# First layer: the decay scan as a matrix product during the transposition of y, and VectorE's statistics folded into the coefficients

**Trace summary.** One profiled execution on the slowest core, in us unless ns is written; L12 is line 12 of the kernel. 1 busy time (PEld: TensorE's weight loads), 2 busy tenths in 40 slices (PEclk: granted clock), 3 DMA queues, 4 the chain that ended last, 5 costly groups with the idle time before them and its releaser, 6 DMA issues.

```text
span 1748.1 us, 24541 instructions; the slowest of 8 cores (1744.1 to 1748.1 us)
## 1 busy us (share of the span) xinstructions
PE 1573.4 (90%) x8511; PEld 774.0 (44%) x8656; DVE 879.9 (50%) x1627; ACT 723.6 (41%) x1116; POOL 244.9 (14%) x214
## 2 busy tenths in 40 slices
PE   3788888944999999999998999999999999699997
PEld 1344444413544444455544444444444444544443
DVE  4799998786212236665434533742224566421122
ACT  5799998378241124443333312421111224614220
POOL 3233323652010013000000000000010000200002
PEclk7899999975999999999999999999999999699998
DMA  9877877684667859910101011573376001596456
GB/s 272 236 260 254 269 240 222 113 135 154 99 105 107 126 125 197 232 29 1 49 1 37 13 49 49 86 123 57 56 117 105 25 26 41 145 217 96 61 84 97
DMA packets 71687, 205.78 MB, mean 118 GB/s; under 512 B 4304, under 2 KB 6432, under 8 KB 71568
## 3 DMA queue, kind: packets, MB, share of 16 engines
q0 software_dynamic: 40464, 93.84, 33.7%
q1 hardware_dynamic: 31104, 110.38, 19.2%
HBM read 229.10 MB, written 33.82 MB: 150 GB/s over the span
## 4 chain that ended last, share of the span: by engine, by line
PE 72%; DVE 8%; DMA 7%; issue 5%; DVEq 4%; POOL 2%; ACT 2%; ACTq 0%; another core or an unknown queue 0%; SPq 0%; POOLq 0%
PE v_h1ps L1260 13%; PE v_h2ps L1277 11%; PE mlp_a L2110 6%; PE mlp_a L2127 6%; PE mlp_a L2142 3%; PE ab_bank L1810 3%; PE ab_bank L1757 3%; PE ab_bank L1803 3%; PE mlp_r L2142 3%; PE ab_bank L1746 3%; DVEq L665 3%; PE ab_bank L1880 2%; DVE scr_v L660 2%; PE ab_bank L1858 2%; DMA wq<-aWq 2%
## 5 line engine op out<-in xcount | busy, mean ns | idle before, releaser
L1260 PE MATMUL v_h1ps<-m_sel_fm,m_w 128*128 128x512 bf16 (+1 forms) x1132 | 227.0, 359 | 4.0 <-DVE m_sel_fm L1114 1.9
L1277 PE MATMUL v_h2ps<-m_w,m_h1q 128*128 128x512 bf16 x1004 | 221.6, 379 | 1.1
L1175 ACT ACTIVATE m_h1q<-v_h1ps,fb_s 128x512 bf16<-128x512 f32 (+1 forms) x144 | 92.0, 640 | 295.8 <-PE v_h1ps L1260 295.7
L1132 DVE SCALAR_TENSOR_TENSOR m_acc<-v_h2ps,w_sel,m_acc 128x512 f32<-128x512 f32 x96 | 71.9, 750 | 246.8 <-PE v_h2ps L1277 218.0
L576 PE MATMUL yps<-ring,wsum 128*32 128x512 f32 (+1 forms) x512 | 147.8, 613 | 26.6 <-POOL wsum L452 26.6
L1260 PEld LDWEIGHTS v_h1ps<-m_sel_fm,m_w 128*128 128x128 bf16 x1152 | 113.6, 99 | 112.9 <-issue 3.9
L660 DVE SCALAR_TENSOR_TENSOR scr_v<-ring,wvs_bc 128x1024 bf16<-128x1024 f32 x128 | 157.2, 1255 | 8.0 <-DMA ring<-x_all 5.1
L1277 PEld LDWEIGHTS v_h2ps<-m_w,m_h1q 128*128 128x128 bf16 x1024 | 100.0, 98 | 120.4
L2078 ACT ACTIVATE gate_prod<-mlp_a 128x512 bf16<-128x512 f32 x64 | 38.2, 597 | 257.2 <-PE mlp_a L2110 257.0
L523 ACT ACTIVATE scr_s<-ring,a_mv 128x1024 bf16<-128x1024 f32 x112 | 127.1, 1141 | 0.0
L517 ACT ACTIVATE scr_s<-ring 128x1024 bf16<-128x1024 f32 x112 | 116.8, 1048 | 16.3 <-DMA ring<-x_all 16.3
(11 more groups left out here) (337 smaller groups left out, 2331.1 us busy)
## 6 DMA issues: line engine op xcount, KB each, us to landing
ring<-x_all SPq DMA_DIRECT2D x64, 1024.0 KB, 10.6
m_w<-fW POOLq DMA_DIRECT2D x15, 2048.0 KB, 18.3
sel_dram<-m_xn SPq DMA_DIRECT2D x32, 264.0 KB, 2.3
y_dram<-x_tok SPq DMA_DIRECT2D x4, 2048.0 KB, 25.4
x_tok<-y_dram SPq DMA_DIRECT2D x16, 512.0 KB, 6.7
x_tok<-y_dram POOLq DMA_DIRECT2D x16, 512.0 KB, 6.2
out<-x_tok SPq DMA_DIRECT2D x4, 2048.0 KB, 30.6
x_tok<-x_all POOLq DMA_DIRECT2D x14, 512.0 KB, 5.5
```

The lines of the kernel that those rows point to most:

```text
L1132: v.scalar_tensor_tensor(out=a_, in0=h2ps[m % 4][:, :], scalar=w_sel[:, rt:rt + 1], in1=a_, op0=ALU.mult, op1=ALU.add).then_inc(sem(V + 'h ...
L1175: s.activation(out=h1q[:, ft * D + r0:ft * D + r0 + w], in_=h1ps[n % 4][:, 0:w], func=AF.Gelu_apprx_tanh, bias=fb1_s[:, q * 8 + ft:q * 8 + ...
L1260: ii = t.matmul(h1ps[n % 4][:, 0:w], lhsT=w1[:, dt * D + ft * P:dt * D + (ft + 1) * P], rhs=sel_fm[:, dt * D + r0:dt * D + r0 + w], start= ...
L1277: ii = t.matmul(h2ps[m % 4][:, :], lhsT=h1q[:, ff * D + rt * P:ff * D + (rt + 1) * P], rhs=w2[:, ff * D + h * 512:ff * D + (h + 1) * 512], ...
```

**Old kernel.**

| | us |
|---|---|
| median of 3 runs | 1750.01 (1749.52 to 1751.09) |
| the profiled execution, its own time | 1749.92 |
| its span on the slowest core, on which the profile is read | 1748.1 |
| VectorE busy, 229 to 295 us (66 us of the y stage) | 60.66 |
| ScalarE busy, the same stretch | 64.63 |
| TensorE busy, the same stretch | 56.38 |
| GpSimd busy, the same stretch | 22.31 |
| TensorE busy, 328 to 371 us (43 us of the K stage) | 38.26 |
| GpSimd busy, the same stretch | 36.17 |

**Reference program.**

```python
def attn_a(x, Wq, Wk, Wv):            # x is already layer-normed; GAMMA = 0.96875
    Q = einsum('bti,id->btd', x, Wq)
    K = einsum('bti,id->btd', x, Wk)
    V = einsum('bti,id->btd', x, Wv)
    m = einsum('btd,bt->td', K, V.sum(axis=-1))
    def step(s, mt):
        s_new = gamma * s + mt
        return (s_new, s_new)
    _, states = lax.scan(step, zeros((D,)), m[1:])
    S = concatenate([states[:1], states], axis=0)
    S = S.reshape(-1, T).T
    return S[None, :, :] * Q

x = x + attn_a(layernorm(x), Wq, Wk, Wv)     # then the routed FFN, attention b, the routed FFN again
```

**Change tried.** The decay over the tokens is linear, so it may be applied to y before Wk. The transposition of y by a bf16 identity becomes a float32 product with a 128x128 matrix of powers of GAMMA (scan_m; scan_first for the first step), which transposes and scans one block at once. What earlier blocks carry in is kept as one value for each feature (carry), which GpSimd multiplies with the powers of GAMMA into a full tile (spread); VectorE adds it when it evicts. In the K stage the scan and GpSimd's products go; VectorE multiplies the PSUM result with Q itself. y has one PSUM buffer instead of two. In whole groups the mean's weighted sum is taken by VectorE with an accumulated output, not by TensorE. The scaling of VectorE's own statistics moves from an operation of its own into the operations that add the epsilon. The scan matrices lie in a part of x_tok that the last Q tile overwrites, so the last two evictions of Q wait for y.

```diff
+def build_scan_consts():
+    t = np.arange(P)
+    lag = t[None, :] - t[:, None]
+    m = np.where(lag >= 0, GAMMA ** np.maximum(lag, 0), 0.0)
+    first = m.copy()
+    first[0, :] = 0.0
+    first[1, 0] = 1.0
+    return {'scan_m': m.astype(np.float32), 'scan_first': first.astype(np.float32),
+            'scan_pow': np.tile(GAMMA ** (t + 1.0), (P, 1)).astype(np.float32)}
...
+        mean4 = yag[:, 24:26]
+        scan_m, scan_first, scan_pow = (x_tok[:, (NT - 1) * D + k * P:(NT - 1) * D + (k + 1) * P] for k in range(3))
+        y_tail = y_fm.bitcast(F32)[:, :].rearrange('p (dt t) -> p dt t', dt=ND)[:, :, T // 2 - P:T // 2]
+        y_last = at_kib('y_last', (P, D), F32, 72)[:, :].rearrange('p (dt t) -> p dt t', dt=ND)
+        carry = [yag[:, 8 * k:8 * k + 8] for k in (1, 2)]
+        spread_home = [x_tok[:, (NT - 2) * D:(NT - 1) * D], at_kib('spread_last', (P, D), F32, 76)[:, :]]
...
-        yps = [es_ps.enter_context(nc.psum_tensor(f'yps{i}', [P, D], F32)) for i in range(2)]
+        yps = es_ps.enter_context(nc.psum_tensor('yps', [P, D], F32))
+        turn = es_ps.enter_context(nc.psum_tensor('own_turn', [P, D], BF16))
+        mps_sum = es_ps.enter_context(nc.psum_tensor('mean_sum', [P, 512], F32))
         qps = es_ps.enter_context(nc.psum_tensor('qps', [P, D], F32))
-        turn = es_ps.enter_context(nc.psum_tensor('turn', [P, D], BF16))
-        mps_sum = es_ps.enter_context(nc.psum_tensor('mean_sum', [P, 512], F32))
+        ysc = es_ps.enter_context(nc.psum_tensor('ysc', [P, D], F32))
...
+            def spread(tt):
+                g.wait_ge(sem('a_yev'), at('a_yev', tt))
+                g.tensor_tensor(out=spread_of(tt), in0=scan_pow.unsqueeze(1).to_broadcast([P, ND, P]),
+                                in1=carry[(tt - 1) % 2].unsqueeze(2).to_broadcast([P, ND, P]), op=ALU.mult).then_inc(sem('a_spread'), 1)
...
+                if gi % 2 == 0 and tt >= 2:
+                    spread(tt - 1)
...
+            spread(NT - 1)
...
-            def state_product(c, side):
-                tt = c + side * (NT // 2)
-                sc = s_fm[:, (c % 2) * T:(c % 2 + 1) * T]
-                g.tensor_tensor(out=x_tok[:, tt * D:(tt + 1) * D], in0=x_tok[:, tt * D:(tt + 1) * D],
-                                in1=sc[:, side::2], op=ALU.mult).then_inc(sem('a_prod'), 1)
...
-            for c in range(ND - 1):
-                g.wait_ge(sem('a_scan'), at('a_scan', 2 * c + 2))
-                for side in range(2):
-                    if c + side >= 2:
-                        g.wait_ge(sem('a_dots'), at('a_dots', 2 * (c - 1) + side))
-                    state_product(c, side)
-                    add_x(2 * c + side)
+            for i in range(2 * (ND - 1)):
+                add_x(i)
...
+            s.wait_ge(sem('a_yev'), at('a_yev', NT - 1))
             q_evict(NT - 2)
+            s.wait_ge(sem('a_yev'), at('a_yev', NT))
             q_evict(NT - 1)
...
             def y_rows(gi):
                 tt, g = gi // 2, gi % 2
-                if g == 0 and tt >= 2:
-                    t.wait_ge(sem('a_ysum'), at('a_ysum', tt - 1))
+                if g == 0 and tt >= 1:
+                    t.wait_ge(sem('a_ysum'), at('a_ysum', tt))
                 t.wait_ge(sem('a_diag'), at('a_diag', gi + 1))
                 for h in range(2):
                     for j in range(4):
-                        t.matmul(yps[tt % 2][lanes_of(gi, j), h * 512:(h + 1) * 512], lhsT=wsum_of(gi, j),
+                        ii = t.matmul(yps[lanes_of(gi, j), h * 512:(h + 1) * 512], lhsT=wsum_of(gi, j),
                                  rhs=x_tile(tile_of(gi, j))[:, h * 512:(h + 1) * 512], start=(g == 0 and j == 0), stop=(g == 1))
-                for j in range(4):
-                    n = tile_of(gi, j)
-                    ii = t.matmul(mps_sum[lanes_of(gi, j), tt % 2:tt % 2 + 1], lhsT=wsum_of(gi, j),
-                                  rhs=mv[:, 2 * n:2 * n + 1], start=(g == 0 and j == 0), stop=(g == 1))
+                if g == 1:
+                    for j in range(4):
+                        n = tile_of(gi, j)
+                        ii = t.matmul(mps_sum[lanes_of(gi, j), tt % 2:tt % 2 + 1], lhsT=wsum_of(gi, j),
+                                      rhs=mv[:, 2 * n:2 * n + 1], start=True, stop=True)
                 ii.then_inc(sem('a_ymm'), 1)
...
-            def y_transpose(tt):
+            def y_scan(tt):
                 t.wait_ge(sem('a_ysum'), at('a_ysum', tt + 1))
-                t.wait_ge(sem('a_ownev'), at('a_ownev', tt + 1))
+                if tt >= 1:
+                    t.wait_ge(sem('a_yev'), at('a_yev', tt))
+                m = scan_first if tt == 0 else scan_m
                 for dt in range(ND):
-                    ii = t.transpose(out=turn[:, dt * P:(dt + 1) * P], in_=y16[:, dt * P:(dt + 1) * P],
-                                     identity=cS['ident16'][:, :])
+                    ii = t.matmul(ysc[:, dt * P:(dt + 1) * P], lhsT=y32_of(tt)[:, dt, :], rhs=m, start=True, stop=True)
                 ii.then_inc(sem('a_ytr'), 1)
...
-                n0 = tile_of(gi, js[0])
-                v.tensor_tensor(out=mv[:, 2 * n0:2 * n0 + 2 * len(js)], in0=mv[:, 2 * n0:2 * n0 + 2 * len(js)],
-                                in1=cS['bn_scale'][:, 0:2 * len(js)], op=ALU.mult)
-                v.drain()
 
             def coefs(gi):
                 c0 = 4 * gi
                 v.wait_ge(sem('a_act'), at('a_act', act_done(gi)))
-                v.tensor_scalar(out=inv4[:, 0:4], in0=mv[:, 2 * c0 + 1:2 * c0 + 8:2], scalar1=D * 1e-05, scalar2=None, op0=ALU.add)
+                k = len(bn_tiles(gi))
+                v.tensor_scalar(out=inv4[:, k:4], in0=mv[:, 2 * (c0 + k) + 1:2 * c0 + 8:2], scalar1=D * 1e-05, scalar2=None, op0=ALU.add)
+                if k:
+                    v.tensor_scalar(out=inv4[:, 0:k], in0=mv[:, 2 * c0 + 1:2 * (c0 + k):2], scalar1=float(D), scalar2=D * 1e-05,
+                                    op0=ALU.mult, op1=ALU.add)
+                    v.tensor_scalar(out=mv[:, 2 * c0:2 * (c0 + k):2], in0=mv[:, 2 * c0:2 * (c0 + k):2], scalar1=-1.0, scalar2=None, op0=ALU.mult)
                 v.drain()
                 v.reciprocal(out=inv8[:, c0:c0 + 4], in_=inv4[:, 0:4])
                 v.drain()
                 v.tensor_tensor(out=coef[:, c0:c0 + 4], in0=dotw[:, c0:c0 + 4], in1=inv8[:, c0:c0 + 4],
                                 op=ALU.mult).then_inc(sem('a_coef'), 1)
+                if gi % 2 == 0:
+                    v.drain()
+                    v.scalar_tensor_tensor(out=inv4[:, 0:4], in0=coef[:, c0:c0 + 4], scalar=1.0, in1=mv[:, 2 * c0:2 * c0 + 7:2],
+                                           op0=ALU.mult, op1=ALU.mult, accum_out=mean4[:, gi // 2 % 2:gi // 2 % 2 + 1])
+                    v.drain()
 
             def own_evict(tt):
                 v.wait_ge(sem('a_owntr'), at('a_owntr', tt + 1))
...
                 v.wait_ge(sem('a_ymm'), at('a_ymm', 2 * tt + 2))
                 if tt >= 1:
                     v.wait_ge(sem('a_ytr'), at('a_ytr', tt))
-                v.tensor_scalar(out=y16[:, :], in0=yps[tt % 2][:, :], scalar1=mps_sum[:, tt % 2:tt % 2 + 1], scalar2=None,
-                                op0=ALU.add).then_inc(sem('a_ysum'), 1)
+                v.tensor_scalar(out=y32_of(tt), in0=yps[:, :].rearrange('p (dt t) -> p dt t', dt=ND), scalar1=mps_sum[:, tt % 2:tt % 2 + 1], scalar2=mean4[:, tt % 2:tt % 2 + 1],
+                                op0=ALU.add, op1=ALU.add).then_inc(sem('a_ysum'), 1)
 
             def y_evict(tt):
                 v.wait_ge(sem('a_ytr'), at('a_ytr', tt + 1))
-                try3 = turn[:, :].rearrange('p (dt t) -> p dt t', dt=ND)
+                ysc3 = ysc[:, :].rearrange('p (dt t) -> p dt t', dt=ND)
                 if tt == 0:
-                    v.tensor_copy(y_fm3[:, :, 0:1], try3[:, :, 1:2])
-                    v.tensor_copy(y_fm3[:, :, 1:P], try3[:, :, 1:P]).then_inc(sem('a_yev'), 1)
+                    v.tensor_copy(carry[0], ysc3[:, :, P - 1])
+                    v.tensor_copy(y_fm3[:, :, 0:P], ysc3).then_inc(sem('a_yev'), 1)
                 else:
-                    v.tensor_copy(y_fm3[:, :, tt * P:(tt + 1) * P], try3).then_inc(sem('a_yev'), 1)
+                    old, new = carry[(tt - 1) % 2], carry[tt % 2]
+                    v.scalar_tensor_tensor(out=new, in0=old, scalar=GAMMA ** P, in1=ysc3[:, :, P - 1], op0=ALU.mult, op1=ALU.add)
+                    v.wait_ge(sem('a_spread'), at('a_spread', tt))
+                    v.tensor_tensor(out=y_fm3[:, :, tt * P:(tt + 1) * P], in0=ysc3, in1=spread_of(tt), op=ALU.add).then_inc(sem('a_yev'), 1)
 
             v.wait_ge(sem('ld_c'), at('ld_c', total('ld_c')))
             v.drain()
...
             own_evict(NT - 1)
             y_finish(NT - 1)
             y_evict(NT - 1)
-            v.memset(decay[:, 0:2], 0.0)
-            v.memset(decay[:, 2:HT + 2], GAMMA)
-            v.drain()
-
             def router_dot(i):
                 c, side = divmod(i, 2)
```

(89 more changed lines are left out.)

**Effect.** The kernel now needs 1.8% more time.

| | before | after |
|---|---|---|
| median, us | 1750.55 | 1782.03 (1783.11 with a fourth execution, left out below) |
| ratio to before | | 1.0181, 95% interval 1.0167 to 1.0195 |
| profiled execution: span of the slowest core | 1748.1 | 1779.5 |
| a regular step of the y stage | 16.45 | 19.01 |
| first K product, median of 8 cores | 309.4 | 347.3 |

The changed kernel is 31.5 us slower. One execution of it, of 1967.26 us, and one of a later run, of 1932.32 us, fell in a slower state of the chip and are left out of all differences and ratios. The last three rows place the loss: the y stage ends 37.9 us later, the K stage gives back 7.4 us, so about 30.5 of the 31.5 us are there when the statistics end, and what follows hardly changes.

What follows compares the result with a forecast made beforehand. VectorE was taken to set the first layer's y stage: 14 steps cost +20 us, the K stage gives back 9, so 11 us slower, shaded to +9 for cheaper prices: 1759 us, range 1748 to 1769.

Steps and rivals of the forecast that it cites:

- VectorE's round sets the y stage: First layer's y stage: VectorE hardly idles in a 16.45 us step, so its gains or losses count about 14 times.
- TensorE's dearer scan product: y stage: TensorE's costlier scan was claimed to fit in its idle time, adding nothing.
- The wait for the spread: y stage: VectorE reaches the eviction near 251.3, GpSimd's spread ends about 252.5; a wait of about 1.1 us.
- VectorE's own operations: y stage: VectorE's operations gained and lost in a step, together +0.4 us.
- The removed scaling: y stage: VectorE loses the 0.63 us scaling with its drain; the next dot started 0.77 us after it.
- the eviction: y stage: VectorE's 0.69 us bf16 copy becomes an addition from float32 PSUM, sized by y_finish's 1.29 us: +0.6 us.
- the mean's sum: y stage: VectorE takes the whole tile's mean with two drains, about 0.4 us a step.
- the odd group: y stage: VectorE gains two short operations in an odd group, about 0.15 us.
- A step grows by 1.4 us: y stage: VectorE's dearer operations and its wait lengthen a step by some 1.4 us, 14 steps by 20 us.
- The K stage gives 8 to 9 us: K stage: scans and GpSimd's products go, VectorE multiplies from PSUM, the last tiles finish near 377: 8 to 9 us gained.
- Shading the sum: Whole kernel: 11 us slower at most of the prices, taken as +9 for a cheaper spread and cheaper small operations.
- the two terms: y stage step: the wait, about 1.1 us, and the net of VectorE's gained and lost operations, +0.4 us.

Runs made afterwards that it cites:

- the early spread: Changed kernel with the spread one group earlier in GpSimd's queue, behind the odd group's narrow wsum, where GpSimd sat idle; 1774.56 us, ratio 1.0132.

**Why the prediction was right in direction and too small.**

The main cause of the outcome is GpSimd's new product, the spread of the carry over a 128x1024 tile, once in each step of the y stage. VectorE's eviction waits 1.54 us for it. With that product cut to one column (the carry is then left out in the others) and all else of the change in place the kernel took 1763.15 us beside 1751.78 us of the kernel before, an excess of 11.4 us against the change's 31.5 us. In that kernel the first K product comes 19.6 us later than before: about 12 us are VectorE's own dearer work (0.95 us in each of 13 regular steps), 1.6 us the one regular step in which the product was left whole, and some 6 us lie at the two ends of the y stage; the K stage then gives back 7.4 us.

- **VectorE's round sets the y stage, so what a step gains counts 14 times.** Right. The step went from 16.45 to 19.01 us and stayed near there through the whole stage. In a regular step TensorE's dearer scan product did fit in its idle time, as forecast: in a run with the spread moved to GpSimd's idle time, TensorE was given a further 0.8 us of work a step and VectorE 0.47 us less, and the kernel got 8.4 us faster still.
- **The wait for the spread, sized at 1.1 us a step.** Right mechanism, mis-sized: it measured 1.6 us. The forecast let GpSimd's ownln take 2.61 us and the spread 2.1 to 2.6; they took 3.10 and 2.86. Neither is arithmetic. ownln ends 0.98 us after VectorE's second dot in both kernels, and the mean's sum had moved that dot back by 0.49 us against it. And with no dot beside it the last spread of the same kernel took 1.90 us, as its own row shows:

```profile
339.30 1.90 POOL L472 TENSOR_TENSOR spread_last<-x_tok,yst_ag 128x1024 f32<-128x1024 f32 x1
```

- **VectorE's own operations, sized at +0.4 us a step.** This is the step that failed: they measured +0.95 us. The removed scaling was booked as a gain of 0.77 us. It is 0.71 us between its neighbours, but the dot behind it, which had started 0.15 us after the end of GpSimd's ownln and now starts 0.55 us before it, went from 1.23 to 1.62 us, so 0.31 us is left. With the scaling put back alone the step was 19.17 us, not 19.01, so removing it was worth 0.16 us. The scaling of two numbers had taken 0.63 us before only because it stood behind ownln, and it ended with it (250.16 and 250.15); the time was GpSimd's, and whoever came next inherited it. In the first step of the kernel before, where the scaling came before ownln, it took 0.16 us:

```profile
41.79 0.16 DVE L674 TENSOR_TENSOR a_mv<-a_mv,cs_bn_scale 128x2 f32<-128x2 f32 x1
42.06 2.24 POOL L462 TENSOR_SCALAR ownln<-ring,a_mv,a_orst 128x1024 bf16<-128x1024 f32 x1 [0.20 <-POOL a_orst L456]
```

Of the other terms the eviction (+0.53 for a forecast 0.6), the mean's sum (+0.47 for 0.4) and the odd group (+0.11 for 0.15) were sized well; the carry (0.1) and y_finish (1.35 us, was 1.29) had been left out.
- **A step grows by 1.4 us, 14 steps by 20 us.** It grew by 2.55 us. From the third ownln to the last, 13 steps apart, the time went from 215.1 to 248.1 us, +33.0, and the whole y stage ended 37.9 us later.
- **The K stage gives 8 to 9 us.** It gave 7.4 us by the medians of the eight cores. VectorE multiplies straight from PSUM as forecast, and TensorE stays without stops, but the end was thought too early: the last products wait in VectorE's queue behind a router product, which starts 7.75 us after the issue of the DMA that brings its x; the median of these DMAs is 7.0 us, and was 5.5 before.
- **Shading the sum from 11 to 9 us.** The prices were taken to be upper bounds. They were durations from a schedule without a spread, in which GpSimd and VectorE already took turns, so they were no bounds at all.

What the two terms had in common was missing from the sum: VectorE's dots and GpSimd's operations do not run at once. With the spread moved to a slot in which GpSimd had been idle for 5 us, the eviction waited no more, but one of VectorE's dots took 2.01 us, not 1.22, and the kernel still took 1774.6 us. When the spread started just before a dot (the run with the scaling put back), it took 1.89 us and the dot 2.79. When the dot came first, the spread took 2.86 and the dot 1.62, which it owed to ownln. In all three cases the dot ended 1.07 to 1.09 us after the GpSimd operation before it had ended (the spread, the spread, ownln). The Trainium skill says this in "SBUF — State Buffer", section "SBUF: two separate sides": the two engines share a pair of ports which is locked for a whole instruction, on VectorE's side by one in a two-port mode or by one with two SBUF inputs where GpSimd's reads SBUF, and the loser blocks. The runs agree: the dot (ring and wvs_bc, both in SBUF) is the instruction that stretches, while the copy of the own tile, whose input is in PSUM, took 0.69 us with the early spread running beside it as it did before the change with GpSimd idle, and y_finish 1.35 us whether GpSimd worked beside it or not. The eviction, with one input in PSUM, is no test, as nothing of GpSimd's ran beside it. One thing does not follow from whoever comes first: the second dot behind y_finish began 0.90 us after ownln and still took 1.22 us, and it was ownln that waited.

Not settled: about 1 us of the loss appears after the first layer's statistics, and 4.9 us (37.9 less 33.0) at the two ends of the y stage; neither was tried by itself. Of the latter 1.3 us lie between the last y_finish and the first K product (3.6 us before, 4.9 after, medians of the cores), where the scan product of the last step takes 1.95 us and the transpositions took 0.61. The early spread gained 8.7 us where 0.8 us in each of 14 steps would be 11. That the step of 17.41 us without the full spread is longer than the 16.45 us of before by VectorE's own work is read from the pieces of a step; only the mean's sum and the scaling were put back by runs.

**What to carry to other kernels.**

Before moving elementwise work to an idle GpSimd, ask what VectorE does in the same microseconds: beside VectorE operations that read two SBUF tiles, GpSimd's time was taken from VectorE in both places of the queue where it was put. A short operation with a long duration (two numbers in 0.63 us) is a wait in disguise, and removing it can hand the wait to its neighbour. And where one engine's in-order round sets a stage, count every small operation and every wait once per step before counting what a later stage saves: here 7 us saved once stood against 2.55 us lost 14 times.

**What the runs showed of the hardware.**

- GpSimd's 128x1024 float32 product with two broadcast inputs took 1.90 us with no dot beside it and 2.86 us when a dot had come first; ownln took 1.19 us once with no dot beside it (near the start of the kernel with the early spread), and 2.61 or 3.10 us in regular steps, where it began during one dot and ended 0.98 us after the next.
- Of two dots in a row beside ownln the second took 1.22 us though it began 0.90 us after ownln. A dot with no dot right before it that began during a wide GpSimd operation ended 1.07 to 1.09 us after it, whether it then took 1.62, 2.01 or 2.79 us.
- Cut to 8 elements a partition the same product still took 1.17 us, but it began during a dot and ended 0.07 us after it, so that is no price of its work. A scaling of two numbers took 0.16 us with no wide GpSimd operation beside it and 0.63 us behind ownln.
- The eight float32 products of the scan (16 records of 128x128) took 2.02 us on TensorE, where the eight bf16 transpositions took 0.61 us. In a regular step no instruction of VectorE waited for them; at the end of the stage they stand in the chain.
